# Gated cross-attention with a mixture of experts: head pairs share column tiles, a PSUM bank of their own for maxima, back-transpositions and rows, and another order of ScalarE's work

## The edit

Two heads now share a column tile of the product with the values. The value rows are padded with zeros so that heads 0 to 7 fill the first 16 of 32 columns and heads 8 to 15 the last 16, and the second product accumulates onto the first. The output of a batch then takes 256 instead of 512 columns: `O` has one bank instead of two, ScalarE copies 256 columns, and two transpositions instead of four bring it back. The bank that comes free is `M`: it holds the transposed maxima ("m"), the back-transposed output ("back") and the transposed rows ("oT"), which were in the banks of X. On PE the transposition of the maxima comes earlier in the step; on ScalarE the copy of the maxima stands between the first two exponentials, and several group tasks change their place; on VectorE `lower_part` comes right after the first two maxima. SP sends the rows of the maxima ahead of the packing, and packs 4 pieces in each of three steps instead of 3 in each of four, each as soon as its own part is there. Kernel code outside the attention steps changes only in bank names and in what is set to zero or one in `vals` at the start.

```diff
-        O = ps("O")
+        O = ps("O", 1)
+        M = ps("M", 1)
...
-            bank0 = [("at", c - 5), ("m", c - 1), second]
-            bank1 = [first, ("back", c - 4), third, ("oT", c - 4)]
+            bank0 = [("at", c - 5), second]
+            bank1 = [first, third]
+            bank2 = [("m", c - 1), ("back", c - 4), ("oT", c - 4)]
...
+        m_out = M[0:HEADS, 0, 0:P]
+        back_out = M[:, 0, 0:2 * L]
+        oT_out = M[:, 0, 2 * L:3 * L]
+        o_out = O[:, 0, 0:2 * L]
...
# SP
-            pieces = [("k", s) for s in range(SLOTS)] + [("q", s) for s in range(SLOTS)]
+            pieces = ([("k", s) for part in range(3) for s in range(SLOTS) if K_PARTS[s] == part] +
+                      [("q", s) for s in range(SLOTS)])
...
-                    sp.wait_ge(k_split, H + 1)
-                    sp.wait_ge(a_k, H + 1)
-                for side, s in pieces[lo:hi]:
-                    if (side, s) == ("q", 0):
-                        sp.wait_ge(q_split, H + 1)
-                        sp.wait_ge(a_q, H + 1)
+                for i in range(lo, hi):
+                    side, s = pieces[i]
+                    part = (K_PARTS if side == "k" else Q_PARTS)[s]
+                    if i % SLOTS == 0:
+                        sp.wait_ge(a_k if side == "k" else a_q, H + 1)
+                    elif part == 1:
+                        sp.wait_ge(k_rest if side == "k" else q_rest, H + 1)
+                    elif part == 2:
+                        sp.wait_ge(k_split if side == "k" else q_split, H + 1)
...
-                if is_group(g + 1):
-                    if g + 1 == 0:
-                        if j == 2:
-                            pack(0, 0, 2 * SLOTS)
-                    else:
-                        pack(g + 1, 3 * j, 3 * j + 3)
                 if is_batch(c - 1):
...
                         sp.dma_start(qp[G % 3][KR + i:P:HALF, :, t0:t0 + L], mrow[p][:, i, :]).then_inc(m_in[p], 16)
+                if is_group(g + 1):
+                    if g + 1 == 0:
+                        if j == 2:
+                            pack(0, 0, 2 * SLOTS)
+                    elif j < 3:
+                        pack(g + 1, 4 * j, 4 * j + 4)
...
# PE, values(n, u, a)
-                    if n >= 2:
-                        pe.wait_ge(a_O, n - 1)
+                    if n >= 1:
+                        pe.wait_ge(a_O, n)
                 for i in range(4):
-                    h = 4 * q + i
-                    mm = nc.tensor.matmul(O[i * HV:(i + 1) * HV, n % 2, q * L:(q + 1) * L], vals[G % 2][:, k, h, :],
-                                          prob[n % 2][:, h * L:(h + 1) * L], start=True, stop=True)
+                    h = 8 * a + 4 * u + i
+                    mm = nc.tensor.matmul(o_out[i * HV:(i + 1) * HV, u * L:(u + 1) * L], vals[G % 2][:, k, h, :],
+                                          prob[n % 2][:, h * L:(h + 1) * L], start=(a == 0), stop=(a == 1))
...
# PE, step(c)
                 if is_batch(c - 2):
                     shifted(c - 2, 0)
+                if is_batch(c - 1):
+                    bank_free(pe, "m", c - 1)
+                    pe.wait_ge(v_red, 4 * c)
+                    nc.tensor.transpose(m_out, negm[(c - 1) % 2][:], ident).then_inc(p_m, 1)
...
-                    for i in range(4):
-                        mm = nc.tensor.transpose(X[:, 1, i * L:(i + 1) * L], oraw[c % 2][:, i * L:(i + 1) * L], ident)
+                    for u in range(2):
+                        mm = nc.tensor.transpose(back_out[:, u * L:(u + 1) * L], oraw[(c - 4) % 2][:, u * L:(u + 1) * L], ident)
                     mm.then_inc(p_back, 1)
-                if is_batch(c - 1):
-                    bank_free(pe, "m", c - 1)
-                    pe.wait_ge(v_red, 4 * c)
-                    nc.tensor.transpose(X[0:HEADS, 0, 0:P], negm[(c - 1) % 2][:], ident).then_inc(p_m, 1)
...
# ScalarE, step(c): the order in which the tasks stand
-   oraw | exps 1, 2 | normed1 (2, 3) | cT | proj k | copy to mrow | first_part k | xnT | proj q | exps 3, 4 | xn2T | onT | normed1 (0, 1) | first_part q | lexp
+   oraw | exp 1 | copy to mrow | exp 2 | cT | proj k | normed1 (2, 3) | exps 3, 4 | xnT | proj q | xn2T | first_part k | first_part q | onT | normed1 (0, 1) | lexp
...
# VectorE, normalise(n)
-                V.tensor_tensor(on[n % 2][:].rearrange("p (h d) -> p h d", d=HD), o[:, :, 0:HD],
-                                rl[:].unsqueeze(2).broadcast_to([P, HEADS, HD]), ALU.mult).then_inc(v_on, 1)
+                for a in range(2):
+                    mm = V.tensor_tensor(on[n % 2][:, a * HALF:(a + 1) * HALF].rearrange("p (h d) -> p h d", d=HD),
+                                         o[:, a, :, 0:HD],
+                                         rl[:, a * HH:(a + 1) * HH].unsqueeze(2).broadcast_to([P, HH, HD]), ALU.mult)
+                mm.then_inc(v_on, 1)
...
# VectorE, value_rows(G): two instructions (heads 0 to 7, heads 8 to 15) instead of one
# VectorE, step(c)
                 if is_batch(c):
                     top(c, 0)
+                if is_batch(c - 1):
+                    lower_part(c - 1)
...
-                if is_batch(c - 1):
-                    lower_part(c - 1)
                 if is_batch(c):
                     top(c, 1)
```

More of the change, by code:

```diff
@@ L60, in sb, with ps @@
             return ctx.enter_context(nc.sbuf_tensor(name, shape, dt))
-        def ps(name):
-            return ctx.enter_context(nc.psum_tensor(name, [P, 2, 512], F32))
+        def ps(name, banks=2):
+            return ctx.enter_context(nc.psum_tensor(name, [P, banks, 512], F32))
         def sem(name):
@@ L120, in flamingo_kernel @@
         vals = [sb(f"vals{i}", [P, GB, HEADS, HV]) for i in range(2)]
-        oraw = [sb(f"oraw{i}", [P, 4 * L]) for i in range(2)]
+        oraw = [sb(f"oraw{i}", [P, 2 * L]) for i in range(2)]
         negm = [sb(f"negm{i}", [P, HEADS]) for i in range(2)]
@@ L219, in x_tasks @@
             second = {1: ("nT", g - 2), 2: ("xT", g + 2), 3: ("q", g + 2)}.get(j)
-            bank0 = [("at", c - 5), ("m", c - 1), second]
-            bank1 = [first, ("back", c - 4), third, ("oT", c - 4)]
+            bank0 = [("at", c - 5), second]
+            bank1 = [first, third]
+            bank2 = [("m", c - 1), ("back", c - 4), ("oT", c - 4)]
             ok = lambda t: t is not None and (is_batch(t[1]) if t[0] in BATCH_TASKS else is_group(t[1]))
-            return [[t for t in bank0 if ok(t)], [t for t in bank1 if ok(t)]]
+            return [[t for t in bank if ok(t)] for bank in (bank0, bank1, bank2)]
         before = {}
-        for bank in range(2):
+        for bank in range(3):
             last = None
@@ L305, in pack @@
                         sp.wait_ge(p_T, 4 * GB * (H - 2))
-                    sp.wait_ge(k_split, H + 1)
-                    sp.wait_ge(a_k, H + 1)
-                for side, s in pieces[lo:hi]:
-                    if (side, s) == ("q", 0):
-                        sp.wait_ge(q_split, H + 1)
-                        sp.wait_ge(a_q, H + 1)
+                for i in range(lo, hi):
[7 more added lines that the diff above has]
+                        sp.wait_ge(k_split if side == "k" else q_split, H + 1)
                     dst = (kp if side == "k" else qp)[H % 3][s:P:HD, :, :]
-                    src = parts[side == "k"][H % 2][:, (K_PARTS if side == "k" else Q_PARTS)[s], :]
+                    src = parts[side == "k"][H % 2][:, part, :]
                     sp.dma_start(dst, src).then_inc((k_in if side == "k" else q_in)[H % 3], 16)
@@ L469, in values @@
                 G, k = n // GB, n % GB
-                q = 2 * a + u
                 pe.wait_ge(a_exp, 2 * (2 * n + u) + a + 1)
@@ L484, in step @@
             def step(c):
-                todo = x_tasks(c)[::-1 if c < 0 else 1]
+                todo = x_tasks(c)[:2][::-1 if c < 0 else 1]
                 groups = [t for bank in todo for t in bank if t[0] not in BATCH_TASKS]
@@ L527, in step @@
                     pe.wait_ge(v_on, c - 3)
-                    nc.tensor.transpose(X[:, 1, 0:L], on[c % 2][:], ident).then_inc(p_oT, 1)
+                    nc.tensor.transpose(oT_out, on[(c - 4) % 2][:], ident).then_inc(p_oT, 1)
                 if is_batch(c - 3):
@@ L549, in hidden @@
                         pe.wait_ge(a_H if f % 2 == 0 else v_H, 2 * (e - 1) + f // 2 + 1)
-                    bank = (TS if f % 2 == 0 else O)[:, f // 2, :]
+                    bank = (TS[:, 0, :], O[:, 0, :], TS[:, 1, :], M[:, 0, :])[f]
                     nc.tensor.matmul(bank, w1s[e % 2][:, f * P:(f + 1) * P], xeT[e % 2][:], start=True, stop=True).then_inc(p_H, 1)
@@ L606, in normed1, with exps @@
                 return mm
-            def exps(n, u):
-                if n >= 2 and u == 0:
+            def exps(n, u, a):
+                if n >= 2 and u == 0 and a == 0:
                     act.wait_ge(p_O, n - 1)
[L611 to L614, removed]
+                act.wait_ge(p_T, 2 * (2 * n + u) + a + 1)
+                first = (2 * a + u) * 4 * L
```

(58 more changed lines are left out.)

## What the kernel has to compute

```python
def attention(x, ctx):                      # x, ctx: (32, 128, 128)
    q = heads(layernorm(x) @ Wq + bq)       # (32, 16, 128, 8)
    k, v = heads(ctx @ Wk + bk), heads(ctx @ Wv + bv)
    attn = softmax(q @ k.T * 8 ** -0.5, axis=-1)
    return merge(attn @ v) @ W_out + b_out
x = x + tanh(g_xattn) * attention(x, ctx)
t = layernorm(x).reshape(4096, 128)
gates = softmax(t @ Wg); e = argmax(gates)  # 8 experts
loc = number of earlier tokens with the same expert   # kept where loc < 512
y = gate[e] * (relu(t @ W1[e] + b1[e]) @ W2[e] + b2[e])   # for kept tokens
out = x + tanh(g_ffn) * y
```

## Baseline

| what | value |
|---|---|
| time, median of 3 runs | 378.04 us (375.63 to 378.64) |
| time of the profiled execution | 377.28 us |
| span of the profiled execution | 374.4 us |
| PE busy | 275.0 us, 73% |
| DVE busy | 206.1 us, 55% |
| POOL busy | 172.8 us, 46% |
| ACT busy | 167.6 us, 45% |
| mean granted TensorE clock | 0.86 |

### One profiled run, no edit

One profiled execution on the slowest core, in us unless ns is written; L12 is line 12 of the kernel. 1 busy time (PEld: TensorE's weight loads), 2 busy tenths in 40 slices (PEclk: granted clock), 3 DMA queues, 4 the chain that ended last, 5 costly groups with the idle time before them and its releaser, 6 DMA issues.

```text
span 374.4 us, 8263 instructions
## 1 busy us (share of the span) xinstructions
PE 275.0 (73%) x3024; PEld 178.1 (48%) x3024; DVE 206.1 (55%) x656; ACT 167.6 (45%) x357; POOL 172.8 (46%) x200
## 2 busy tenths in 40 slices
PE   0446649859979779869869889996831499999930
PEld 0223424525655555546546556663521257667730
DVE  6253425755868655967877887782322033544330
ACT  7343327347676364765766665665100132232100
POOL 3355614333545751880881862507055003555662
PEclk9998558879999876998999998999555599999985
DMA  3954762331522521522432522207211524556300
GB/s 83 312 142 132 180 198 85 109 89 37 144 59 61 170 59 29 158 66 66 121 91 80 157 58 61 75 4 197 58 39 64 150 56 126 167 160 200 89 38 22
DMA packets 48535, 39.26 MB, mean 105 GB/s; under 512 B 9618, under 2 KB 44071, under 8 KB 48496
## 3 DMA queue, kind: packets, MB, share of 16 engines
q1 hardware_dynamic: 44784, 28.67, 28.2%
q0 software_dynamic: 3712, 10.07, 8.3%
HBM read 13.72 MB, written 12.65 MB: 70 GB/s over the span
## 4 chain that ended last, share of the span: by engine, by line
PE 25%; POOL 22%; issue 21%; DVE 10%; ACT 8%; DMA 7%; SPq 4%; POOLq 1%; ACTq 0%; DVEq 0%
POOL out_dram L1034 5%; DMA qp<-mrow 4%; POOL rec_dram L982 4%; PE X L507 4%; PE O L479 4%; POOL rs L962 3%; SPq L314 3%; PE S L449 2%; DVE negm L720 2%; PE X L413 2%; ACT xn L605 2%; ACT prob L614 2%; DVE nm L781 2%; PE TS L464 2%; PE X L407 2%
## 5 line engine op out<-in xcount | busy, mean ns | idle before, releaser
L720 DVE TENSOR_REDUCE negm<-S 128x4 f32<-128x512 f32 x128 | 82.0, 680 | 20.6 <-PE S L449 19.6
L614 ACT ACTIVATE prob<-TS 128x512 f32<-128x512 f32 x128 | 69.5, 599 | 31.2 <-PE TS L464 31.1
L479 PE MATMUL O<-prob,vals 128*32 128x128 f32 x1024 | 58.8, 305 | 0.0
L464 PE MATMUL TS<-qp,kp 64*128 64x128 bf16 x512 | 29.6, 229 | 14.8 <-DMA qp<-mrow 14.1
L507 PE MATMUL X<-cst,oraw 128*128 128x128 f32 x128 | 24.2, 319 | 18.1 <-ACT cT L633 15.4
L982 POOL DMA_INDIRECT rec_dram<-rec,slot x32 | 31.8, 992 | 11.2 <-issue 11.2
L449 PE MATMUL S<-kp,qp 62*128 62x128 bf16 x512 | 33.8, 237 | 4.2 <-DVE negm L720 2.1
L249 POOL TENSOR_TENSOR rest_k<-full_k,parts_k 128x512 f32<-128x512 f32 x7 | 8.1, 1153 | 61.7 <-ACT parts_k L596 61.7
L1034 POOL DMA_INDIRECT out_dram<-fin,tok x32 | 31.3, 979 | 11.2 <-issue 11.2
L479 PEld LDWEIGHTS O<-prob,vals 128*32 128x32 f32 x1024 | 21.1, 113 | 21.1 <-issue 10.3
L449 PEld LDWEIGHTS S<-kp,qp 62*128 62x128 bf16 x512 | 19.8, 101 | 22.1 <-issue 12.6
(11 more groups left out here) (112 smaller groups left out, 526.0 us busy)
## 6 DMA issues: line engine op xcount, KB each, us to landing
kp<-parts_k SPq DMA_DIRECT2D x48, 128.0 KB
qp<-parts_q SPq DMA_DIRECT2D x48, 128.0 KB, 2.4
rec_dram<-zeros POOLq DMA_DIRECT2D x8, 516.0 KB, 4.9
xr<-rec_dram SPq DMA_DIRECT2D x8, 260.0 KB, 2.9
c_sb<-in_ctx_dram SPq DMA_DIRECT2D x8, 256.0 KB, 4.5
out_dram<-rec SPq DMA_DIRECT2D x8, 256.0 KB, 2.8
w1s<-in_L_ffn_W_dram SPq DMA_DIRECT2D x8, 256.0 KB, 3.1
w2s<-in_L_ffn_W_dram SPq DMA_DIRECT2D x8, 256.0 KB, 2.7
```

The lines of the kernel that those rows point to most:

```text
L464: mm = nc.tensor.matmul(TS[:, a, i * L:(i + 1) * L], kp[b][rows, h, t0:t0 + L], qp[b][rows, h, t0:t0 + L], start=True, stop=True)
L479: mm = nc.tensor.matmul(O[i * HV:(i + 1) * HV, n % 2, q * L:(q + 1) * L], vals[G % 2][:, k, h, :], prob[n % 2][:, h * L:(h + 1) * L], star ...
L614: nc.scalar.activation(prob[n % 2][:, first:first + 4 * L], TS[:, a, :], ACT.Exp).then_inc(a_exp, 1)
L720: V.tensor_reduce(negm[n % 2][:, first:first + 4], S[:, a, :].rearrange("p (h k) -> p h k", k=L), AX.X, ALU.max, negate=True).then_inc(v_r ...
```

## A guess before measuring

PE's two waits and halved back-transpositions offered about 41 us, but a loop through POOL was to limit the middle groups; gains of 6 + 8 + 5 = 19 us, less 2, gave 361 us, range 349 to 373 (8 in 10).

## On the chip

New time over old: 0.9261, so faster.

The changed kernel takes 349.14 us (median of 10 runs, 346.73 to 353.82) against 379.18 us before (10 runs): a ratio of 0.9261, 95% interval 0.9206 to 0.9315, about 28 us less. This ratio leaves out as slow the runs more than 1.5% above the fastest of their kernel (five before, 379.68 to 383.14 us, and one after) and compares the means of the others, 376.94 and 349.08 us. The span of the profiled execution fell from 374.4 to 346.8 us.

What follows compares the result with a forecast made beforehand.

Steps and rivals of the forecast that it cites:

- The sum: Attention steps: 6 us from middle, 8 from first two, 5 from last two groups, 19 us, less 2 for VectorE and start.
- two waits of PE: PE in the attention steps: 14.1 us for rows of the maxima and 15.4 us for cT's bank, both attacked by the change.
- halving the back-transpositions: PE in the attention steps: back-transpositions, 24.2 us busy, are halved, so about 12 us of PE go.
- the first two groups about 4 us each: First two groups of the attention steps: a gain of about 4 us each, 8 us in the total.
- the four middle groups 6 us in all: Middle four groups, which have the loop through POOL: a gain of about 1.5 us each, 6 us in the total.
- a loop through POOL: Key split to end of root: POOL works almost without a gap for 14.4 of a group's 27.3 us, whatever PE does.
- the warning that the new order lengthens the loop: ScalarE: first key part behind two exponentials and query projection lengthens POOL's loop; at worst POOL some 3 us later per middle group.
- the last two groups 5 us: Last two groups of the attention steps: a gain of about 2.5 us each, 5 us in the total.
- The way to the other side: Later key part delays POOL some 3 us per middle group, O's single bank adds waits: about 383 us; slower by over 1%: 0.09.

Runs made afterwards that it cites:

- the structure alone: Head pairs, one bank of O and the bank M put into the kernel before, everything else as before: 376.32 us, ratio 0.9976.

## Looking back

### Why the prediction had the direction right and the gain too small

The forecast was 361 us, with a range of 349 to 373; the kernel took 349.14 us. The sum had a gain of 17 us, and the span fell by 27.6 us. Below, the attention steps are cut by the starts of POOL's split of the keys into six groups of four batches: the first two, four middle ones, and what comes behind.

**The main cause.** The first two groups gave 17.0 of the 27.6 us (58.1 us before, 41.1 after), and there SP's part of the change decides. With it alone on the kernel before, these two groups took 44.4 us; with it alone put back in the changed kernel, 60.6 us. SP issues its transfers in program order. Before the change it waited for POOL's last part of the keys or queries, packed three pieces, and only then sent the rows of the maxima, which the shifted scores need. The chain of waits of the kernel before shows it in the first group (start, us, what):

```profile
46.92 1.40 SPq L314
...
48.37 0.55 SPq L331
...
48.97 4.58 DMA qp<-mrow
```

The rows (L331) left 1.5 us after ScalarE's copy of the maxima, behind the packing (L314), and the shifted scores began at 53.59, 5.2 us after the rows had left. With SP's part alone the same rows left at once, and the scores began 2.3 us after that.

In the later groups SP's waits for POOL cost next to nothing as long as the maxima were made late: over all 32 batches SP held the rows back 5.4 us. They matter once the maxima are made early. With SP's order, waits and packing alone put back in the changed kernel, SP held the rows back 47.1 us (2.9 us with the change whole; SP's waits for POOL's last parts were longer too, 99.5 us against 52.0 before the change), and the kernel took 382.72 us, more than the 376.30 us of the kernel before beside it.

ScalarE's order is needed too: with it alone put back the kernel took 371.32 us, and the back-transposition waited 24.0 us for VectorE's share of the maxima, which the late copy delays and which lies ahead of it in the bank M. Its price by waiting alone is not shown: of the 18.0 us that the middle groups lost, 13.4 were PE's busy time at a granted clock of 0.83 (0.87 to 1.00 with the change whole), and 4.6 idle time. Neither part gives the gain by itself: SP's part alone on the kernel before gave 371.22 us against 377.89, where 9.3 of the 13.7 us that the first two groups gave were lost again in the middle groups, with 10.1 us more of PE's busy time at a lower clock. The shared column tiles and the new bank alone gave 376.32 us against 376.30; whether the new orders would do without them was not run, and the earlier places on PE and VectorE were not put back alone.

The Trainium skill, "DMA: Bandwidth & Descriptors", section "Anatomy of one DMA — SWDGE (gpsimd) path", says that DMA engines don't wait on semaphores and that any wait happens on the issuing sequencer before dispatch. The section is on transfers that GpSimd issues; SP's trace agrees on its own queue: with its part put back, rows ready at 122.43 us left at 126.01, after SP's wait for POOL and three other transfers.

**The sum, term by term.**

- The prediction named two waits of PE as what goes: that of the shifted scores for the rows (14.1 us), and that of the back-transposition for the bank that cT, the transposed context, occupies (15.4 us). They went: 1.7 and 6.1 us are left, the last under a new name. But PE's wait for the rows that POOL normalises for the experts rose from 6.5 to 23.0 us, which the sum did not have.
- It took halving the back-transpositions for about 12 us of PE that go. PE's busy time in them fell by 9.2 us (24.2 to 15.0), but the head pairs and the bank, which bring this, did not move the time alone. Whether it counts in the changed kernel is not shown: doubling the transpositions there wasn't tried.
- It gave the first two groups about 4 us each, 8 in all. They gave 6.8 and 10.3, 17.0 in all. This is the term that was most too small, by 9 us. The price was read from PE's waits alone, and those for the rows were 7.8 us in these two groups; PE's idle time there fell by 11.4 us and its busy time by 5.6. That a late row also stalls the maxima and the next rows behind it was not followed. The chain of the kernel before shows the same in the second group: split of the keys, packing, rows, shifted scores.

```profile
58.02 1.15 POOL rest_k L249
...
60.37 1.17 POOL parts_k L252
...
62.92 1.69 SPq L314
...
65.25 1.81 DMA qp<-mrow
...
67.11 0.41 PE TS L464 x8
```

- It gave the four middle groups 6 us in all, because a loop through POOL (split of the keys, scatter, roots, then nm, normalised rows, cT, key projection, next split; nm is the shift of the normalisation) would set their length. They gave 10.8 us. The loop is there: after the change the last three of them take 26.5 to 27.1 us, and PE waits 3.35 to 3.48 us in each for POOL's normalised rows, which it did not do before. With the first key part moved back to right behind the key projection, two of these four groups fell by 2.0 and 2.1 us and the kernel took 337.22 us. So the warning that the new order lengthens the loop was right in kind; it had some 3 us for each of these groups, and the new place of the first key part cost 4.6 us in the four, 10.0 us of the span in all. What the sum left out is PE's busy time, which makes 9.3 of the 10.8 us. In the last three groups PE's idle time hardly changed (4.6 to 4.9 us each before, 4.2 to 4.5 after), while its busy time was 28.08, 24.11 and 22.70 us before, at a mean granted clock of 0.79, 0.94 and 1.00, and 22.16, 22.04 and 22.91 us after, at 0.94, 0.94 and 0.87. The gains of 6.3, 2.2 and 0.2 us thus go with the clock of the kernel before. These are figures of one execution of each kernel. Half of the 9.3 us is about what the halved back-transpositions take off in four of eight groups (an estimate: half of 9.2 us), and what set the clock is open.
- It gave the last two groups 5 us. They and all behind them gave 0.5 us. PE's waits for the rows there, 3.0 us before, are gone, but its wait for POOL's normalised rows behind the last split of the keys rose from 6.5 to 12.8 us. This term was 4.5 us too high and offset half of what the first two groups were too low; had it come true with the others as measured, the time would have been below the range, so that it lies just inside is luck.
- The way to the other side, a late key part and a wait for the single bank of O, came true in its parts (2.2 us of waits for O) but not in its size. Without SP's part the kernel would have been slower: 382.72 us. That this is close to the 383 us named for it is chance, since it came through SP's queue and not through POOL's loop.

**What falls of what was expected later.** That the structure alone would bring half of the gain was wrong: with the maxima behind the back-transposition in one bank, the wait for cT became a wait for VectorE. That the order of rows and packing was the heart of SP's part is not borne out either: packing ahead of the rows but with the finer waits and the three steps took 357.73 us, so the order is worth 8.6 us there, and the waits and steps 25.0 us beside it. The finer waits and the three steps were not run apart, so which of them carries the 25.0 us stays open.

### What to carry to other kernels

An engine that only issues transfers still has a program order: list its waits, and look for a transfer that the critical engine needs behind a wait for something that it doesn't need. Then compare when the data of that transfer is ready with when it leaves: SP waited 52.0 us for POOL here, but held the rows back only 5.4 us, until the earlier copy of the maxima let such waits hold them back 47.1 us. Wait for the very part that a piece reads, and put the short urgent transfer first. When a change moves several orders at once, an idle time in the profile is not what its removal gives: it can be worth more (7.8 us of row waits in the first two groups, 17.0 us of gain with all that hung on them) or come back under another name, and the parts can be worth nothing alone (0 and 7 us here) and 28 us together. Read busy time and granted clock beside the waits before a difference is put down to a wait.

### What the runs showed of the hardware

The same instruction of VectorE (nm, 128x4 elements) took 0.16 us in four of its eight executions after the change and 1.11 to 1.12 us in the other four. In the short ones POOL had not yet begun the split of the queries; the long ones began just after it and lasted as long as its first instruction. Two of the timelines of VectorE and POOL, first a short one:

```profile
61.81 0.16 DVE L798 SCALAR_TENSOR_TENSOR nm<-mv,rs 128x4 f32<-128x4 f32 x1 [0.25 <-POOL rs L982]
```

```profile
62.46 1.20 POOL L256 TENSOR_TENSOR rest_q<-full_q,parts_q 128x512 f32<-128x512 f32 x1
```

and a long one:

```profile
137.04 1.11 DVE L798 SCALAR_TENSOR_TENSOR nm<-mv,rs 128x4 f32<-128x4 f32 x1 [2.99 <-POOL rs L982]
```

```profile
136.98 1.15 POOL L256 TENSOR_TENSOR rest_q<-full_q,parts_q 128x512 f32<-128x512 f32 x1
```

It ends at 138.15, POOL's at 138.13. The Trainium skill, "SBUF — State Buffer", section "Who interferes with whom", says that an instruction of VectorE with two inputs in SBUF contends with one of GpSimd that reads SBUF, and that the later one blocks until the first is done. The trace agrees, with 1.11 us against 0.16. This 0.95 us lies in the loop of the middle groups; taking it out was not tried.
